# Key features of a linear-attention block: 48 matmuls on four row groups of TensorE in place of 24 on two

## What was changed

The key features are computed by 48 matmuls of 32 channels (2 heads) and 128 feature columns on four row groups, one bank of PSUM per row group, in place of 24 of 64 channels and 256 columns on two. A bank now holds both sequences of the pair. TensorE signals the banks at the end of all 48 (before, two banks after each half). ScalarE still copies four banks of 512 elements per partition, each for a quarter of the heads of both sequences, and waits for all 48 matmuls before the first copy. The gather of the first sequence waits for four copies, where it waited for two. The block-diagonal feature matrix is loaded as four blocks of 32 x 128 in place of two of 64 x 256, so its split into halves is 128 columns wide and not 256.

```diff
--- before.py
+++ after.py
@@ -10,7 +10,6 @@
 KD = D // P
 NH, HD, FD = 16, 16, 64
 HALF = NH * FD // KD
-QUART = HALF // 2
 PAIRS = NH // 2
 AUG = HD + 1
 E, M = 8, 896
@@ -76,15 +75,14 @@
 
 
         wk_s, wv_s, wo_s = (raw[:, i * KD * D:(i + 1) * KD * D].rearrange("p (k d) -> p k d", k=KD) for i in range(3))
-        bdk_s = raw[:, 3 * KD * D:3 * KD * D + QUART]
-        bdq_s = raw[:, 3 * KD * D + QUART:3 * KD * D + QUART + P]
+        bdk_s, bdq_s = (raw[:, 3 * KD * D + i * P:3 * KD * D + (i + 1) * P] for i in range(2))
 
         wq_s = sb("wq_s", [P, KD, D])
         kv_halves = sb("kv_halves", [P, 4, KD, D], F32R)
         wk_hi, wk_lo, wv_hi, wv_lo = (kv_halves[:, i] for i in range(4))
         wo_hi, wo_lo = sb("wo_hi", [P, KD, D], F32R), sb("wo_lo", [P, KD, D], F32R)
 
-        bdk_hi, bdk_lo = sb("bdk_hi", [P, QUART], F32R), sb("bdk_lo", [P, QUART], F32R)
+        bdk_hi, bdk_lo = sb("bdk_hi", [P, P], F32R), sb("bdk_lo", [P, P], F32R)
         bdq_hi, bdq_lo = sb("bdq_hi", [P, P], F32R), sb("bdq_lo", [P, P], F32R)
         bq_s, bk_s = sb("bq_s", [P, KD]), sb("bk_s", [P, KD])
         bv_s, bo_s = sb("bv_s", [P, D]), sb("bo_s", [P, D])
@@ -278,8 +276,8 @@
 
             sp.dma_start(c_in[:], context(0)).then_inc(c_loaded, 16)
             load_x(0)
-            for i in range(2):
-                sp.dma_start(bdk_s[64 * i:64 * i + 64, :], bdk[64 * i:64 * i + 64, i * QUART:(i + 1) * QUART]).then_inc(bdk_loaded, 16)
+            for i in range(4):
+                sp.dma_start(bdk_s[32 * i:32 * i + 32, :], bdk[32 * i:32 * i + 32, i * P:(i + 1) * P]).then_inc(bdk_loaded, 16)
             load_x(1)
             sp.dma_start(wq_s[:], wqT.rearrange("(k p) n -> p k n", p=P)).then_inc(wq_loaded, 16)
             for i in range(4):
@@ -565,13 +563,13 @@
                 for o in range(2):
                     for h in range(KD):
                         for part in range(3):
-                            for g in range(2):
-                                at = slice(64 * g, 64 * g + 64)
-                                last = nc.tensor.matmul(bank[2 * o + g][:, h * 2 * P:(h + 1) * 2 * P],
+                            for r in range(4):
+                                at = slice(32 * r, 32 * r + 32)
+                                last = nc.tensor.matmul(bank[r][:, (o * KD + h) * P:(o * KD + h + 1) * P],
                                                         (kT_lo if part == 1 else kT_hi)[at, h, o * P:(o + 1) * P],
                                                         (bdk_lo if part == 2 else bdk_hi)[at, :],
                                                         start=(part == 0), stop=(part == 2))
-                                if h == KD - 1 and part == 2:
+                                if o == 1 and h == KD - 1 and part == 2:
                                     last.then_inc(kf_done, 1)
 
             def query_features(i):
@@ -629,7 +627,7 @@
 
             def gather(i, o):
                 pe.wait_ge(v_m_ready, 2 * i + o + 1)
-                pe.wait_ge(kf_ready, 4 * i + 2 * o + 2)
+                pe.wait_ge(kf_ready, 4 * (i + 1))
                 if i > 0:
                     pe.wait_ge(att_ready, i)
                 if i > 0 and o == 1:
@@ -888,11 +886,10 @@
                     nc.scalar.activation(v_m[:, o].rearrange("p h c -> p (h c)"), v_aug[:, o].rearrange("p h c -> p (h c)"),
                                          ACT.Copy, scale=mask_s[:, s:s + 1]).then_inc(v_m_ready, 1)
 
-            def key_features(i, b):
-                o, g = b // 2, b % 2
-                act.wait_ge(kf_done, 4 * i + b + 1)
-                nc.scalar.activation(kf[:, o].rearrange("p (h g n) -> p g h n", h=KD, g=2)[:, g],
-                                     bank[b][:].rearrange("p (h n) -> p h n", h=KD), ACT.Relu).then_inc(kf_ready, 1)
+            def key_features(i, r):
+                act.wait_ge(kf_done, 4 * i + 4)
+                nc.scalar.activation(kf[:].rearrange("p o (h r n) -> p r o h n", h=KD, r=4)[:, r],
+                                     bank[r][:].rearrange("p (o h n) -> p o h n", o=2, h=KD), ACT.Relu).then_inc(kf_ready, 1)
 
             def query_features(i, r):
                 act.wait_ge(qf_done, 4 * i + 4)
@@ -1283,7 +1280,7 @@
             nc.vector.tensor_copy(wk_hi, wk_s).then_inc(wk_halves, 1)
             low_weights(wk_halves, wk_lo, wk_s, wk_hi)
             statistics(0, CUT[1])
-            dve.wait_ge(bdk_loaded, 32)
+            dve.wait_ge(bdk_loaded, 64)
             nc.vector.tensor_copy(bdk_hi[:], bdk_s).then_inc(bdk_halves, 1)
             low_weights(bdk_halves, bdk_lo[:], bdk_s, bdk_hi[:])
             normalise(0)
```

## What the kernel has to compute

```python
k = heads(key, Wk, bk, Sk); v = heads(value, Wv, bv, Sk)      # [B, 16, 128, 16]
q_prime = relu(einsum('bhnd,fd->bhnf', q, Wqf))               # Wqf, Wkf: [64, 16]
k_prime = relu(einsum('bhnd,fd->bhnf', k, Wkf)) * mask
kv = einsum('bhnf,bhne->bhfe', k_prime, v)
qkv = einsum('bhmf,bhfe->bhme', q_prime, kv)
out = qkv / (einsum('bhmf,bhf->bhm', q_prime, k_prime.sum(axis=2)) + 1e-8)
x = x + out @ Wo.T + bo
x = x + mixture_of_experts(layernorm(x))                      # top 2 of 8, width 896
```

## Where the time went without the edit

| what | us |
| --- | --- |
| median of 3 runs | 522.84 (519.69 to 525.66) |
| the profiled execution: its own time | 521.5 |
| the profiled execution: its span | 519.7 |
| TensorE matmuls busy | 461.2 (89%) |
| VectorE, ScalarE, GpSimd busy | 209.9, 229.0, 232.1 |
| mean granted TensorE clock | 0.936 of full |

### One profiled run, no edit

One profiled execution on the slowest core, in us unless ns is written; L12 is line 12 of the kernel. 1 busy time (PEld: TensorE's weight loads), 2 busy tenths in 40 slices (PEclk: granted clock), 3 DMA queues, 4 the chain that ended last, 5 costly groups with the idle time before them and its releaser, 6 DMA issues.

```text
span 519.7 us, 11730 instructions
## 1 busy us (share of the span) xinstructions
PE 461.2 (89%) x3665; PEld 427.2 (82%) x3666; DVE 209.9 (40%) x569; ACT 229.0 (44%) x477; POOL 232.1 (45%) x222
## 2 busy tenths in 40 slices
PE   3879699989989899789849999989999999999961
PEld 3768698879979888689839999979999999999961
DVE  4325675663564755813123333223233233332320
ACT  3517466643674445316163327245237255233320
POOL 5301828655387526407456216628326529321211
PEclk9969899995798899979969999999999999999996
DMA  8460101244002622602524422442722441212120
GB/s 259 123 233 23 40 23 62 70 146 162 32 33 74 232 92 52 159 17 32 188 66 157 109 34 39 154 116 30 238 43 31 160 114 30 31 30 31 34 32 10
DMA packets 34519, 46.05 MB, mean 89 GB/s; under 512 B 3488, under 2 KB 29344, under 8 KB 34464
## 3 DMA queue, kind: packets, MB, share of 16 engines
q1 hardware_dynamic: 22304, 31.82, 18.4%
q0 software_dynamic: 6576, 8.82, 10.1%
q10 hardware_dynamic: 5584, 4.76, 3.5%
HBM read 32.63 MB, written 12.76 MB: 87 GB/s over the span
## 4 chain that ended last, share of the span: by engine, by line
PE 65%; DVE 8%; DMA 8%; ACT 5%; POOL 5%; issue 5%; SPq 2%; ACTq 1%; POOLq 1%; DVEq 0%
PE bank L782 27%; PE twin L796 14%; PE twin L653 5%; PE bank L815 4%; PE bank L570 3%; DMA out_rows<-qf,x_all 2%; POOL w_lo L468 2%; DVE prob L1181 2%; DMA raw<-in_w 2%; PE bank L551 2%; DMA c_in<-in_ctxT 2%; PE bank L524 1%; PE twin L761 1%; PE bank L587 1%; PE bank L526 1%
## 5 line engine op out<-in xcount | busy, mean ns | idle before, releaser
L478 POOL DMA_INDIRECT out_rows<-qf,x_all x35 | 54.6, 1561 | 157.3 <-ACT qf L1006 155.8
L782 PE MATMUL bank<-w_hi,c_hi 128*128 (+1 forms) x280 | 107.9, 385 | 3.5 <-POOL w_lo L468 1.6
L782 PE MATMUL bank<-w_lo,c_hi 128*128 (+1 forms) x280 | 104.3, 372 | 0.0
L796 PE MATMUL twin<-w_hi,kv_halves 128*128 (+1 forms) x490 | 96.6, 289 | 5.3 <-issue 5.3
L1265 DVE TENSOR_TENSOR x_all<-bank,x_all 128x448 f32<-128x448 f32 x70 | 43.6, 624 | 125.9 <-ACT x_all L1023 125.9
L468 POOL TENSOR_TENSOR w_lo<-raw,w_hi 128x1792 f32 x18 | 75.9, 4406 | 20.7 <-ACT w_hi L1016 18.3
L796 PEld LDWEIGHTS twin<-w_hi,kv_halves 128*128 128x128 f32 x490 | 78.8, 192 | 6.3 <-issue 6.2
L1023 ACT ACTIVATE x_all<-bank 128x448 f32<-128x448 f32 x70 | 37.9, 543 | 98.8 <-PE bank L782 88.6
L782 PE MATMUL bank<-w_hi,c_lo 128*128 (+1 forms) x280 | 81.2, 372 | 0.0
L1271 DVE TENSOR_TENSOR kv_halves<-bank,kv_halves 128x512 fp32r<-128x512 f32 x66 | 38.6, 624 | 77.7 <-ACT kv_halves L1028 76.8
L796 PE MATMUL twin<-w_lo,kv_halves 128*128 (+1 forms) x245 | 69.4, 283 | 0.0
(11 more groups left out here) (218 smaller groups left out, 755.5 us busy)
## 6 DMA issues: line engine op xcount, KB each, us to landing
raw<-in_w SPq DMA_DIRECT2D x24, 896.0 KB
x_all<-bucket ACTq DMA_DIRECT2D x31, 129.0 KB, 2.1
c_in<-in_ctxT SPq DMA_DIRECT2D x8, 256.0 KB, 2.7
out_rows<-x_all SPq DMA_DIRECT2D x8, 256.0 KB, 2.1
bucket<-pad_rows SPq DMA_DIRECT2D x13, 129.0 KB, 7.4
x_all<-in_x SPq DMA_DIRECT2D x2, 512.0 KB, 6.3
x_all<-bucket SPq DMA_DIRECT2D x6, 129.0 KB, 2.6
x_all<-in_x SPq DMA_DIRECT2D x1, 768.0 KB, 5.8
```

The lines of the kernel that those rows point to most:

```text
L478: pool.indirect_dma_start(out=out, out_offset=bass.IndirectOffsetOnAxis(ap=x_in[:, v, D:D + 1].bitcast(U32), axis=0), in_=y[:, v, :], in_o ...
L782: last = nc.tensor.matmul(bank[b][:, 0:MC], stationary[:, k, :], w[:, bass.ds(at + (of + k * M + c * MC), MC)], start=(k == 0 and part == ...
L796: last = nc.tensor.matmul(bank[6][:, 0:D], stationary[:, k, :], w[:, bass.ds(at + (2 * W13 + k * D), D)], start=(k == 0 and part == 0 and ...
```

## On the chip

The edit cost 4.4% of the run time.

| | before | after |
| --- | --- | --- |
| median | 521.37 us (10 runs, 518.75 to 525.66) | 544.51 us (10 runs, 541.98 to 547.29) |
| profiled execution: time, span | 521.5, 519.7 us | 546.84, 545.1 us |
| mean granted TensorE clock | 0.936 | 0.880 |
| half-clock time in the first 210 us | 37.5 us | 99.0 us |
| first key-feature matmul of step 3, of step 7 | 79.0, 162.7 us | 89.2, 184.9 us |

The ratio is 1.0443, with a 95% interval of 1.0406 to 1.0479: slower by 4.4%, 23 us. Steps are counted from 0; step i works on the keys of pair i. The half-clock time is the sum of the stretches in which the trace records TensorE at 1.2 and not 2.4 GHz; the record begins with the first rise of the clock, at 16.3 us before and 18.7 us after.

A forecast was written before the change was run, and what follows sets the result against it. TensorE was taken as nearly gapless, with 0.3 us of slack over ScalarE's copies; 0.0 to 0.15 us gained per pair, 0 to 1.2 over eight, partly swallowed: 522.8 - 0.6 = 522.2 us, range 518.5 to 525.5 in eight cases of ten.

The forecast's parts named there:

- The stage's own length: Key-feature stage on TensorE: 48 matmuls at 0.028 to 0.033 us apiece, 1.35 to 1.6 us, saving 0.05 to 0.3 us.
- The start of the copies: ScalarE's key-feature copies: start at about 80.6 instead of 80.03 us, run without the wait, end at 82.8 as before.
- All copies waiting for the whole stage: Ahead of the query features: copies' end limits their start, so even 0.7 us saved brings them forward about 0.6 at most.
- The clock taken as constant: TensorE over eight pairs: 0 to 1.2 us gained in all, with no term for a change of clock.
- The way to the other side: Key-feature stage: 0.038 us pitch kept, stage 1.8 us, each pair loses 0.3 to 0.4 us, 525.5 us; no separate chance given.
- The lower end of the range: Key-feature stage: if columns alone set the pace, 0.5 us gained per pair, giving 518.5 us.

## Afterwards

### Why the prediction was wrong

The change slowed the kernel from 521.4 to 544.5 us (ratio 1.0443, interval 1.0406 to 1.0479). Predicted was 522.2 us, within 518.5 to 525.5, with 0.09 for slower by over 1%.

**The main cause.** In steps 3 to 7 (step i computes the key features of pair i) GpSimd's indirect DMAs run beside the key-feature stage, and there the completion of the 48 small matmuls is held back: the semaphore comes 2.3 to 3.6 us after the last of them has started, and 0.7 to 1.0 us after the last of the four DMAs has ended, where with 24 matmuls it came 0.4 to 1.6 us after the last start. At that place the granted clock falls to 1.2 GHz in each of the five steps, for 10 to 14 us. With the old matmuls and the waits of the change the stretch from the key features of step 3 to those of step 7 took 78.6 us with 13.7 us of half clock; with the new matmuls in steps 3 to 7 alone it took 95.4 us with 51.2. The waits ahead of the query features in these steps hardly differ (4.1 and 4.8 us in total, 6.6 after the full change), so the loss lies in the half clock. With the new matmuls in steps 3 to 7 alone the kernel took 538.65 us, and on the same chip with them in steps 0 to 2 alone 526.35; with them nowhere but under the same waits it took 525.93. A stage put at the end of the kernel, in the midst of four indirect DMAs and at half clock, signalled 3.39 to 3.41 us after its last start in the new shape and 0.43 to 0.44 in the old, three times each. That the steps with DMAs carry 12 to 13 of the 23 us is shown by these runs. That the held-back completion is what brings the clock down there is shown only in part: each fall came within 2 us of the late semaphore.

**The stage's own length: right, at the lower end.** 48 matmuls were put at 0.028 to 0.033 us apiece and 1.35 to 1.6 us, against 1.63 us for the 24. Measured were starts 0.0275 us apart, and 1.34 us a stage against 1.44 when both run alone. The Trainium skill, "TensorE: Matmul & The Clock Gate", section "Wait — 56ns, not 53.3ns?", states that the time from start to start never drops below about 25 ns however few the columns; the trace agrees, as its 27.5 ns stays above that.

**The start of the copies: the step that failed.** The prediction let the copies begin as the last matmul ends, at 80.6 us, and finish at 82.8, as before. In step 3 they began 3.1 us after the last matmul's start. The profile of before had the sign of it: the stage was over at 80.7 us by the chain of waits, but ScalarE's third copy began at 81.71, and its idle 0.60 us was read as waiting for matmuls that had in fact ended by the model. That one microsecond was the same lag. It was not carried over to the new stage, whose semaphore in that step came 0.9 us after the last DMA had ended. The late copies by themselves cost little, as the waits above show; the larger bill came through the clock.

**All copies waiting for the whole stage: nearly right.** It was expected to give back what the quicker stage wins. The old matmuls with these waits took 525.93 us, 2.8 us above before on the same chip and within the spread of the runs.

**The clock taken as constant: wrong.** The sum used rows at full clock for all eight pairs. This term, put at nothing, is the larger part of the miss: 37.6 us more of half clock between steps 3 and 7 went with 16.8 us more of time, at nearly equal waits. With 16 spare matmuls in the place of the wait in six steps the lag stayed and the clock still fell, but came back sooner: the half-clock time went from 99.0 to 61.4 us, and the kernel took 536.39 us, 8 less between medians than after the change (ratios to before 1.0364 and 1.0443, with intervals that overlap). The Trainium skill, "TensorE: Matmul & The Clock Gate", section "What's actually happening", has the clock set by how busy the array has been recently. The traces agree in that a filled wait shortened the half clock; they do not for the rise, where the measurement decides: with twelve new stages back to back, TensorE busy for 28.00 of 28.00 us by the profile, the clock stayed at half, while the old ones had it back after two stages.

**The way to the other side: the wrong mechanism.** It was a slower pitch of the small matmuls, 0.038 us, 3 us in eight pairs and 525.5 us. The pitch did not rise, and the loss of 23 us was more than seven times what it allowed. The lower end of the range was 0.3 us off its own sum, without weight here: eight times 0.5 us from 522.8 is 518.8 and not 518.5.

What stays open: how much of the 10.2 us by which step 3 already began later is the change's, as step 3 began anywhere from 79.0 to 86.6 us in traces with the same old matmuls ahead of it; 5.5 of the 18.6 us between the kernel with the new waits alone and the kernel after; how much of the half clock in steps 3 to 7 is due to the held-back completions and how much to the new stage, which doesn't raise the clock; and by what path the DMAs hold back TensorE. Moving the DMAs behind the copies made the key features prompt (0.38 us) but delayed the stages after them, and the kernel took 546.93 us, so it doesn't answer this. With the old matmuls and the same move it took 544.85 us.

### What to carry to other kernels

When matmuls are cut into more and smaller ones, ask not only for their pitch but for when their semaphore comes, and look for a consumer in the profile of before that starts later than the last matmul's end: here that gap was 1.0 us with the 24 matmuls and 2.8 with the 48. See what GpSimd's DMAs run beside: here the new stage was handed over only 0.7 to 1.0 us after the whole series of four had ended, so its finish was to be read from the DMAs and not from the matmuls. And a thin place of two or three microseconds on TensorE can go with ten of half clock behind it, so price it with the clock it may lose.

### What the runs showed of the hardware

- Beside GpSimd's indirect DMAs (0.96 us each, one every 1.27 us), TensorE's matmuls start on time at first (48 within 1.29 us), but their semaphore comes late (3.07 us after the last start); under an unbroken series of DMAs TensorE came nearly to a stop: 24 matmuls of 64 channels and 256 columns took 12.83 us, where they take 1.44 alone.
- Within the same burst of four DMAs and at half clock, 48 matmuls on four row groups signalled 3.4 us after their last start and 24 on two 0.43 us. The new stage's last semaphore event came 0.70 to 1.04 us after the end of the last DMA in all fifteen steps looked at (steps 3 to 7 after the change, with the filled wait, and with the new matmuls in these steps alone), and 0.88 to 0.89 in the three bursts. At full clock in the kernel the old shape is late too, by 1.3 to 1.6 us in four of its five steps with DMAs, but signals ahead of that end or within 0.04 us of it.
- Twelve stages of the new shape back to back ran from 575 to 606 us at half clock and did not raise it, in one run; twelve of the old shape had it back after two. From a full clock both kept it, the new one over 25 us.
- At the start of the kernel the clock first rose at 15.4 to 16.5 us in the four traces with old matmuls in step 0. In the six with new ones it rose at 18.7 to 20.0 us in four, and at 10.5 and 11.2 us, ahead of the stage, in the other two.
- The modelled end of a matmul can be microseconds from its real completion; in step 3 after the change it was 90.80 and 93.58 us. An idle consumer with the releaser "remote" was the only sign of it in the timeline.
